# A chunked scan whose decay differences come from two 96-row products

### What does this kernel compute?

```python
xBC = silu(conv1d(xBC) + conv_b)            # 4 taps, causal
dt = softplus(zxbcdt[..., -NHEADS:] + dt_bias)
def step(h, inp):                            # 8 heads of 32, state 16
    x_t, B_t, C_t, dt_t = inp
    h = exp(dt_t * A) * h + dt_t * x_t * B_t
    y_t = einsum('bhpn,bn->bhp', h, C_t) + D_param * x_t
y = layernorm(y); y = sigmoid(y @ W_gate.T) * y
return concat([silu(z0) * x0, y], -1) @ W_out.T
```

### What was edited?

The differences of a chunk become one 512-column product per bank of 96 rows: `cumT`'s rows 0 to 95 against `steps_of`, which holds constant -1 rows and, diagonally, the chunk's own cumulated sums; ones stand in extra columns of `cs`, so in extra rows of `cumT`. The sums' rows are put into `steps_of` by small DMAs of the sync engine, eight for a pair of chunks, in two slots. The mask product is gone: VectorE multiplies the B-C product by a triangle (`bct`), and the mix takes the minimum of `Eb` and 1. All chunks' inputs are turned in bank 2, y in bank 3, where it was in half of bank 4. The z projections (items 3 and 4) move from chunk 3 to chunk 2, one tap from chunk 2 to chunk 1, the LayerNorm statistics from chunk 3 to chunk 2. At the top level the allocation of `own` moves behind `mamba(env)`.

```diff
@@ -1740,9 +1740,8 @@
         env[k] for k in ("nc", "X", "XN", "XT", "MV", "PS", "w", "banks", "dt", "ws", "ecum", "etot", "cumT", "idb", "Y", "YMV", "mlp"))
     with ExitStack() as ctx:
         sb, sem = phase(nc, ctx, "ms")
-        sel = sb("sel", [P, MH * P], BF16)
-        nsel = sb("nsel", [P, MH * P], BF16)
-        mask = sb("mask", [P, 4, P], BF16)
+        steps_of = sb("steps_of", [96, 2, 2, MH * P], BF16)
+        bct = sb("bct", [P, 2, P])
         yT = sb("yT", [P, DI])
         acc = sb("acc", [P, 3, N])
         xc = sb("xc", [P, 2, 2, N])
@@ -1772,8 +1771,10 @@
         small, root_ready = sem("small"), sem("root")
         normed, pool_normed, x_turned, x_copied = sem("normed"), sem("pool_normed"), sem("x_turned"), sem("x_copied")
         raw, steps, act_done, cum_sums, cum_turned, cum_copied = (sem(n) for n in ("raw", "steps", "act_done", "cum_sums", "cum_turned", "cum_copied"))
-        cs_cleared, cum_cleared, logged = sem("cs_cleared"), sem("cum_cleared"), sem("logged")
+        cs_cleared, ones_set, logged = sem("cs_cleared"), sem("ones_set"), sem("logged")
         weights_ready, rest_copied = sem("weights"), sem("rest_copied")
+        spread, diagonal = sem("spread"), [sem(f"diagonal{i}") for i in range(2)]
+        triangled = sem("triangled")
         slanded = sem("slanded")
         prep = sem("prep")
         p1_full = sem("p1_full")
@@ -1803,11 +1804,11 @@
         ITEMS = [("bc", 0, 48), ("xs", 0, P), ("xs", 1, P), ("z0", 0, P), ("z0", 1, P), ("x0", 0, P), ("x0", 1, P)]
 
 
-        PROJECTED = [(0, 1), (2,), (), (3, 4)]
+        PROJECTED = [(0, 1), (2,), (3, 4), ()]
 
         FIRST_ROWS = 2
 
-        TAPPED = [((0, 1), (0, 2), (0, 3)), ((1, 1), (1, 2)), ((1, 3),), ()]
+        TAPPED = [((0, 1), (0, 2), (0, 3)), ((1, 1), (1, 2), (1, 3)), (), ()]
 
         def normalise(eng, t):
             return eng.tensor_scalar(XN[:, t, :], X[:, t, :], MV[:, t, 0:1], rstd[:, t:t + 1], ALU.subtract, ALU.mult)
@@ -1822,6 +1823,22 @@
 
             sp.wait_ge(x_turned, G)
             sp.dma_start(sel32[:, :], env["s_in"]).then_inc(slanded, 16)
+
+            sp.wait_ge(prep, 1)
+            slots = steps_of[:, :, :, :].rearrange("p u c k -> p (u c) k")
+            sp.dma_start(slots[:, 1:4, :], slots[:, 0:1, :].to_broadcast([96, 3, MH * P])).then_inc(spread, 16)
+            sp.wait_ge(spread, 16)
+            for q in range(NT // 2):
+                if q < 4:
+                    sp.wait_ge(cum_copied, 1)
+                else:
+                    sp.wait_ge(rest_copied, q // 4)
+                if q >= 2:
+
+                    sp.wait_ge(diff, 2 * q - 2)
+                for h in range(MH):
+                    sp.dma_start(steps_of[MH + h:96:32, q % 2, :, h * P:(h + 1) * P],
+                                 cumT[h:96:32, 2 * q * P:(2 * q + 2) * P].rearrange("p (c t) -> p c t", c=2)).then_inc(diagonal[q % 2], 16)
 
         @block.tensor
         def _(pe):
@@ -1861,16 +1878,14 @@
             def turn_sums():
 
                 pe.wait_ge(steps, 14)
-                pe.wait_ge(cs_cleared, 1)
+                pe.wait_ge(ones_set, 3)
                 for q in range(4):
                     for c in range(8):
                         mm = pe.transpose(banks[2 + q].bitcast(BF16)[0:96, c * P:(c + 1) * P], cs[:, q * 8 + c, :], idb[:, :])
                     mm.then_inc(cum_turned, 1)
 
             def sums_copied():
-                pe.wait_ge(prep, 3)
                 pe.wait_ge(cum_copied, 1)
-                pe.wait_ge(cum_cleared, 1)
 
             RATES = [turned_rows, cumulative_sums, turn_sums, sums_copied]
 
@@ -1890,7 +1905,6 @@
             def chunk_front(b, u, c):
 
                 ci = b * 4 + c
-                p = c % 2
                 cols = slice(c * P, (c + 1) * P)
                 if c == 0:
                     pe.wait_ge(conv_ready, b * 4 + 4)
@@ -1899,8 +1913,8 @@
 
                     pe.wait_ge(rest_copied, 3)
 
-                pe.wait_ge(mixed, ci + 1)
-                T = banks[2 + p]
+                pe.wait_ge(triangled, ci)
+                T = banks[2]
                 for m in range(2):
                     pe.transpose(T[:, m * P:(m + 1) * P], xc[:, u, m, cols], w("ident"))
                 pe.transpose(T[:, DI:DI + 16], BT[:, u, cols], w("ident", 16)[:, 0:16])
@@ -1909,14 +1923,13 @@
             def chunk_differences(ci):
 
 
+                q2 = ci // 2
+                if ci % 2 == 0:
+                    pe.wait_ge(diagonal[q2 % 2], 16 * MH * (q2 // 2 + 1))
                 pe.wait_ge(decay, ci + 1)
-                cum = cumT[:, bass.ds(ci * P, P)]
+                cum = cumT[0:96, bass.ds(ci * P, P)]
                 for q in range(2):
-                    pe.matmul(banks[q], cum, nsel[:, q * 512:(q + 1) * 512], start=True, stop=False)
-                    pe.matmul(banks[q], idb[:, :], mask[:, :, :].rearrange("p a b -> p (a b)"), start=False, stop=False)
-                    for h in range(4):
-                        k = 4 * q + h
-                        mm = pe.matmul(banks[q][:, h * P:(h + 1) * P], sel[:, k * P:(k + 1) * P], cum, start=False, stop=(h == 3))
+                    mm = pe.matmul(banks[q], cum, steps_of[:, q2 % 2, ci % 2, q * 512:(q + 1) * 512], start=True, stop=True)
                 mm.then_inc(diff, 1)
 
             def chunk_back(b, u, c):
@@ -1933,7 +1946,7 @@
                 pe.matmul(banks[5][0:16, 0:DI], xt[:, p, DI:DI + 16], xw[:, p, :], start=True, stop=True).then_inc(s_sums, 1)
 
 
-                pe.wait_ge(y_used, ci + 2)
+                pe.wait_ge(skipped, ci * 2)
                 pe.wait_ge(mixed, ci + 3)
                 for h in range(MH):
                     j, q = h % 4, h // 4
@@ -1943,8 +1956,9 @@
             def chunk_turn(ci):
 
                 pe.wait_ge(skipped, (ci + 1) * 2)
+                pe.wait_ge(y_used, ci + 2)
                 for m in range(2):
-                    mm = pe.transpose(banks[4][:, DI + m * P:DI + (m + 1) * P], yT[:, m * P:(m + 1) * P], w("ident"))
+                    mm = pe.transpose(banks[3][:, m * P:(m + 1) * P], yT[:, m * P:(m + 1) * P], w("ident"))
                 mm.then_inc(y_sums, 1)
 
             def one(b, u, scan, proj):
@@ -1995,7 +2009,7 @@
                 act.wait_ge(steps, 10)
                 act.activation(ry, rt, ACT.Exp).then_inc(act_done, 1)
 
-                act.wait_ge(prep, 3)
+                act.wait_ge(prep, 1)
 
             def copy_sums():
 
@@ -2029,7 +2043,7 @@
 
                 if ci >= 2:
                     act.wait_ge(intra, ci - 1)
-                act.activation(xt[:, p, :], banks[2 + p][:, 0:DI + 16], ACT.Copy).then_inc(xt_ready, 1)
+                act.activation(xt[:, p, :], banks[2][:, 0:DI + 16], ACT.Copy).then_inc(xt_ready, 1)
 
             def chunk_decay(ci):
 
@@ -2108,9 +2122,6 @@
                 pool.wait_ge(small, 5)
                 for g in range(G):
                     normalise(pool, g * TPG + TPG - 1).then_inc(pool_normed, 1)
-                pool.wait_ge(pool_normed, G)
-                pool.memset(cumT[96:P, :], 0.0).then_inc(cum_cleared, 1)
-                pool.wait_ge(cum_cleared, 1)
 
             def one(b, u, scan, proj):
                 if not scan:
@@ -2149,8 +2160,10 @@
                     if t % TPG < TPG - 1:
                         normalise(dve, t).then_inc(normed, 1)
                 dve.tensor_copy(idb[:, :], w("ident"))
-                dve.tensor_copy(mask[:, :, :], w("negT").unsqueeze(1).to_broadcast([P, 4, P])).then_inc(prep, 1)
                 dve.memset(cs, 0.0).then_inc(cs_cleared, 1)
+                dve.wait_ge(cs_cleared, 1)
+                for part in range(3):
+                    dve.memset(cs[:, :, 32 * part + MH:32 * part + 2 * MH], 1.0).then_inc(ones_set, 1)
                 for k, j in TAPPED[0] + TAPPED[1] + TAPPED[2]:
                     other_tap(0, 0, k, j)
 
@@ -2172,8 +2185,7 @@
 
             def select_rows():
                 dve.wait_ge(slanded, 16)
-                dve.tensor_copy(sel[:, :], sel32[:, :]).then_inc(prep, 1)
-                dve.tensor_scalar(nsel[:, :], sel32[:, :], -1.0, None, ALU.mult).then_inc(prep, 1)
+                dve.tensor_scalar(steps_of[:, 0, 0, :], sel32[0:96, :], -1.0, None, ALU.mult).then_inc(prep, 1)
 
             def sums():
 
@@ -2209,15 +2221,22 @@
                     dve.wait_ge(taps, b * 6 + 3 * k + 3)
                     dve.sem_inc(p1_dve, 1)
 
+            def triangle(ci):
+
+                p = ci % 2
+                dve.wait_ge(xt_ready, ci + 1)
+                dve.tensor_tensor(bct[:, p, :], banks[2][:, DI + 16:DI + 16 + P], w("tri"), ALU.mult).then_inc(triangled, 1)
+
             def mix(b, c):
                 ci = b * 4 + c
                 p = c % 2
+                triangle(ci)
                 dve.wait_ge(decay, ci + 2)
-                bcs = banks[2 + p][:, DI + 16:DI + 16 + P].unsqueeze(1).to_broadcast([P, MH, P])
-
-
-                dve.wait_ge(xt_ready, ci + 1)
```

(20 more changed lines are left out.)

### What did one profiled run look like?

One profiled execution on the slowest core, in us unless ns is written; L12 is line 12 of the kernel. 1 busy time (PEld: TensorE's weight loads), 2 busy tenths in 40 slices (PEclk: granted clock), 3 DMA queues, 4 the chain that ended last, 5 costly groups with the idle time before them and its releaser, 6 DMA issues. The chain is left out here.

```text
span 832.1 us, 10805 instructions; the slowest of 8 cores (824.4 to 832.1 us)
## 1 busy us (share of the span) xinstructions
PE 647.6 (78%) x3649; PEld 386.4 (46%) x3649; DVE 527.6 (63%) x1437; ACT 356.2 (43%) x586; POOL 206.3 (25%) x289
## 2 busy tenths in 40 slices
PE   0999668999999996998896967996684506767975
PEld 0786354454455453776784542222352303433443
DVE  5466974778877776452685667872668478266622
ACT  1454355666666663332454321465223332222541
POOL 0200313444443341443841160000013104000000
PEclk9999778999999996999899885898696556566986
DMA  9100000000000000000300003000000000020000
GB/s 272 48 0 1 0 26 1 2 1 2 1 2 1 1 2 0 1 1 1 102 1 1 1 1 67 1 1 2 0 1 0 0 0 1 0 48 21 3 1 13
DMA packets 5503, 13.06 MB, mean 16 GB/s; under 512 B 1128, under 2 KB 4040, under 8 KB 5064
## 3 DMA queue, kind: packets, MB, share of 16 engines
q1 hardware_dynamic: 5016, 9.38, 4.1%
q10 hardware_dynamic: 432, 2.99, 1.3%
HBM read 9.25 MB, written 0.26 MB: 11 GB/s over the span
## 5 line engine op out<-in xcount | busy, mean ns | idle before, releaser
L1637 DVE TENSOR_REDUCE a_mx<-PS 128x1 f32<-128x512 f32 (+3 forms) x128 | 68.5, 584 | 28.8 <-PE PS L1467 17.2
L1577 ACT ACTIVATE a_Pb<-PS 128x1024 f32<-128x1024 f32 (+3 forms) x64 | 52.9, 865 | 67.5 <-PE PS L1502 35.3
L1887 PE MATMUL PS<-XT,W 128*128 128x512 f32 (+1 forms) x112 | 61.7, 663 | 0.0
L476 ACT ACTIVATE r_gates<-PS,W 128x256 f32<-128x256 f32 x96 | 41.0, 474 | 46.8 <-PE PS L433 44.7
L1465 PE MATMUL PS<-Ks,Qs 128*128 128x512 bf16 (+3 forms) x128 | 46.6, 417 | 13.3 <-DMA Ks<-a_kparts 9.5
L2220 DVE TENSOR_TENSOR XN<-XN,PS 128x1024 f32<-128x1024 f32 x32 | 38.7, 1211 | 20.5 <-ACT ms_xt L2032 17.9
L427 PE MATMUL PS<-XT,W 128*128 128x256 f32 x192 | 49.6, 396 | 1.6 <-DMA own_slot<-own 1.6
L433 PE MATMUL PS<-r_c,W 128*128 128x256 f32 x192 | 47.8, 386 | 0.0
L2039 ACT ACTIVATE XN<-PS 128x1024 f32<-128x1024 f32 x32 | 32.9, 1029 | 24.9 <-PE PS L1919 24.8
L427 PEld LDWEIGHTS PS<-XT,W 128*128 128x128 f32 x192 | 37.9, 199 | 7.6 <-DMA own_slot<-own 2.0
L1500 PE MATMUL PS<-Qs,Ks 128*128 128x512 bf16 (+3 forms) x128 | 35.9, 358 | 5.7 <-DMA Qs<-a_mT 4.9
(11 more groups left out here) (406 smaller groups left out, 1582.0 us busy)
## 6 DMA issues: line engine op xcount, KB each, us to landing
W<-w ACTq DMA_DIRECT2D x1, 1900.0 KB, 16.9
W<-w SPq DMA_DIRECT2D x1, 1900.0 KB, 20.7
WE<-e SPq DMA_DIRECT2D x1, 1536.0 KB, 11.0
Qs<-a_qparts SPq DMA_DIRECT2D x12, 112.0 KB
Ks<-a_kparts SPq DMA_DIRECT2D x12, 112.0 KB
X<-x SPq DMA_DIRECT2D x2, 512.0 KB, 7.6
X<-x ACTq DMA_DIRECT2D x2, 512.0 KB, 8.0
r_w_raw<-q SPq DMA_DIRECT2D x1, 560.0 KB, 7.9
```

The lines of the kernel that those rows point to most:

```text
L476: act.activation(gates[:, h_, k, :], banks[3 * h_ + k][:, 0:HALF], fn, bias=w(b)).then_inc(gate_ready, 1)
L1577: act.activation(Pb[:, kt % 2, 2 * pair:2 * pair + 2, q0:N], PS[:, 2 * pair:2 * pair + 2, q0:N], ACT.Exp).then_inc(exped, 1)
L1637: take(kind, n, lambda bank: dve.tensor_reduce(mx[:, g % 2, qt * JH + j:qt * JH + j + 1], bank[:, 0:cols], AX_X, ALU.max))
L1887: pe.matmul(banks[6 + (7 * v + k) % 2][0:rows, :], env["W"][:, a:a + rows], XT[:, bass.ds(b * N, N)], start=True, stop=True).then_inc(p1_f ...
```

### How fast was the old version?

| what | before |
|---|---|
| time, median of 3 runs | 834.96 us (831.42 to 836.27) |
| profiled execution, time | 833.91 us |
| its span, slowest core | 832.1 us |
| PE busy | 647.6 us (78%) |
| DVE busy | 527.6 us (63%) |
| ACT busy | 356.2 us (43%) |
| granted clock of that core, mean | 0.853 |
| one batch of the scan (start of `mb_Y` L2255 at 197.37, again at 221.04) | 23.67 us |

### What was expected?

TensorE was taken to bound the kernel while the batches run, at granted clock 1.00. Batches of 21.3 us instead of 23.7 save 19 us and the start loses 3: 835 - 19 + 3 = 819 us, range 808 to 829.

### Did it help?

New time over old: 1.042, so slower.

The change made the kernel slower: 870.0 us against 833.3 us (medians of 4 runs each), a ratio of 1.042 (95% interval 1.036 to 1.048).

The account below looks back on a forecast made before the run.

Parts of the forecast that it names:

- The step that failed: While batches run, TensorE bounds the kernel, busy 23.0 of 24 us at granted clock 1.00; waiting for a higher clock gives nothing.
- The strongest way to the other side: Eight small transfers per chunk pair are slow; 2 us new wait in each of 16 pairs gives 842 us; slower: 0.06.
- Differences: A chunk's decay differences on TensorE take 0.42 us instead of 1.27, saving 0.85 us in each of 32 chunks, 27 us.
- VectorE would limit the taps' chunks: VectorE, with 20.0 us of work per batch, limits these chunks; batches of about 21.3 us instead of 23.7, 19 us saved.
- The mix "should stay at 1.21 us": On VectorE, the 1024-column mix keeps its 1.21 us; only one 128x128 product per chunk is added, at most 1.3 us per batch.
- The wait of the intra-chunk products for y: TensorE's 0.54 us wait for y to be read goes, about 1 us per batch.
- The start: First differences wait for rows that go by DMA after the copy, ahead of the Silus; 3 us lost, once.

### Why was the prediction wrong?

Forecast were 819 us (808 to 829) and faster at 0.88; measured were 870.0 us against 833.3 us, 4.2% slower.

**The main cause.** The change moved the two z projections, 2 us of TensorE work per batch, from behind the last chunk's differences to ahead of them. They had filled part of the 4.85 us in which ScalarE makes that chunk's Exp, loads a table and makes four Silus, which the next batch's first turning waits for. Without them TensorE idles 2.38 us there in every batch, and then the granted clock falls from 1.00 to 0.50, in most batches for about 10 us: four 512-column projection products that take 1.98 us take 3.78. A batch went from 23.7 to 27.3 us. Three runs show it: with the projections alone put back the changed kernel took 846.8 us instead of 870.0; the kernel before with the projections moved (and one tap, which the move needs) took 880.2 us instead of 833.6; and the changed kernel with the projections made twice, the second time in the gap, took 842.9 us, faster with more work (a single run). Of the two, wait and clock, the clock is the larger part: in the changed kernel, batches with the same wait of 2.38 us but a mean clock of 0.93 took 24.6 to 24.8 us, so at least 2.5 of the 3.6 us between 23.7 and 27.3 come with the clock. In the kernel before with the projections moved, the same comparison gives 27.7 us at 0.94 against 30.6 us at 0.83; there 4 us are lost even at 0.94. What sets how long the clock stays low behind the same wait, no run shows.

**The step that failed** stands in the first sentence of the forecast: TensorE bounds the kernel and is granted its full clock, "so waiting for a higher clock gives nothing there". I took the clock of 1.00 as a property of the stretch. It was one of the order of the work: the longest waits of TensorE in a batch before were about half a microsecond (0.46 and 0.54 us). I never asked what the moved projections had been standing beside, though the chain from Exp to the first turning was in the trace; the sum does not have the move at all. The strongest way to the other side was named wrongly too: it was the small transfers that bring each pair's rows, at 842 us, but after the start no differences waited half a microsecond for them on the slowest core.

The Trainium skill, "TensorE: Matmul & The Clock Gate", section "HAM oscillation — how this bites in real kernels", tells of a kernel whose TensorE waits in every pass of its loop, falls back to the low clock in each, and pays the penalty once per pass. The trace agrees: 0.50 behind the gap, and 0.81 as the mean of every batch of the slowest core, where the kernel before stayed at 1.00.

**Point by point:**

- Differences: 0.42 us forecast for a chunk's two products. At the full clock they occupy TensorE from 234.54 to 234.99, 0.45 us. Right; 0.82 us less per chunk than the 1.27 us before. But it bought little, because TensorE soon waited elsewhere.
- VectorE would limit the taps' chunks, with batches of 21.3 us. The limit was right, its size not. With the projections put back batches took 23.9 us, although VectorE's work was 20.2 us, about as forecast (20.0, which took the busy time of a window of 24.0 us for that of a batch of 23.7; scaled it is 19.8): it stands in an order. TensorE waits 1.76 us for the skip, which stands behind three taps of the convolution, and 0.79 us for the mix; and the clock is 0.93. With one tap and the layer statistics put back in their places as well, the wait for the skip was 0.67 us, the batches 22.2 us where the clock stayed at 1.00 and 22.7 to 23.5 us where it was 0.93, and the kernel 1.0053 of the one before, instead of 1.0157. So VectorE's new order costs about 1%, the second cause, and part of it again by way of the clock.
- The mix "should stay at 1.21 us": it took 1.22 to 1.23 us where no GpSimd instruction ran beside it (17 of 32) but 1.42 us on average, 6.8 us more in 32 mixes. It now reads both operands from SBUF, and where a GpSimd instruction ran beside it the mix took 1.33 to 1.99 us, and at 1.99 us the other was long too: 1.89 us for the sum of a tap that takes 1.08 us. Before, with one operand from PSUM, all 32 mixes took 1.20 to 1.22 us, with a GpSimd instruction beside them or not.
- The wait of the intra-chunk products for y, 0.54 us, would go, worth about 1 us per batch: that for y went, but at the same place they wait 0.54 us for the mix.
- The start: 3 us forecast. The first differences come 8.3 us after the copy of the sums began, on every core, and came 1.1 to 2.9 us after it before, so nearer 7 us (medians 8.3 and 1.3). On one queue the eight issues take 6.1 us of it, about 0.75 us each, and the differences start 1.1 us after the last. With four of the eight first transfers issued by ScalarE they started 5.9 to 6.4 us after the copy began, but the kernel's time did not change with it (847.0 us against 846.8).

What remains at 1.0053, with both orders restored, lies ahead of the scan's first skip: from the first to the last skip that kernel takes 174.6 us, 2.9 us less than the kernel before, but the first skip begins 4.9 us later (146.8 us against 141.9, medians of the cores of one execution each). The start's wait for the small transfers stands in that stretch; no run took it away as a whole, so that it is all of the 4.9 us is not shown.

On the mix: the Trainium skill, "SBUF — State Buffer", section "Who interferes with whom", says that a VectorE instruction with two SBUF inputs contends with a GpSimd instruction that reads SBUF. The trace agrees, by the overlapping pairs above (1.99 us beside 1.89 us); no run here took the overlap away by itself.

### What carries over to other kernels?

When a change moves work of the bounding engine, look at what other engine's chain that work was covering: here 2 us of projections covered ScalarE's 4.85 us, and moving them cost 23 us, most of what the 27 us of products taken away were to give. A granted clock of 1.00 holds only for the gaps that the order leaves; where a change opens a longer one in every pass of a loop, like the 2.38 us here, put a term for the clock into the sum. And once the bounding engine is relieved, add up the next one's chain in order, not its busy time: VectorE's 20.2 us of work gave batches of 23.9 us, at a clock of 0.93.

### What was not expected of the hardware?

- One gap of 2.4 us in TensorE's work, with one of 0.54 us ahead of it, was followed by half the granted clock for about 10 us (0.50 from 251 to 259), though TensorE was busy nearly all through them. Behind the same gap, 2.38 us, the clock was low for much less time in some batches of other cores (0.93 over a batch of 24.7 us). In the run with the projections made twice it stayed at 1.00 behind gaps of 1.21 us, and dipped in some batches 2 to 3 us behind one of 0.70 us.
- More TensorE work made the kernel faster: 842.9 us against 870.0 us.
- A small transfer (1.5 KB) issued by the sync engine occupied it for 0.70 us, and 16 of them in a row took 12.07 us, about 0.75 us each. A pair of chunks needs eight.
- VectorE's mix with both operands from SBUF took 1.22 us alone and 1.99 us beside a GpSimd sum, which itself took 1.89 instead of 1.08 us.
